# GpSimd makes both normalisations, VectorE copies the odd early parts, a projection is cut in halves between transposes

**Profile.** The page is one execution under the profiler, slowest core; times in us unless marked ns, Lnnn a source line. Parts: engine busy times, 40 slices in busy tenths (PEclk is TensorE's granted clock), DMA queues, the critical chain, the costliest instruction groups (busy, mean ns, idle before and its releaser), DMA issues.

```text
span 263.4 us, 7397 instructions
## 1 busy us (share of the span) xinstructions
PE 216.2 (82%) x2712; PEld 158.4 (60%) x2712; DVE 193.4 (73%) x535; ACT 180.6 (69%) x511; POOL 123.2 (47%) x123
## 2 busy tenths in 40 slices
PE   7886897797599879979989989786948499789963
PEld 7774675575377657657657767564426366456652
DVE  3442376686758798888888776687398999999970
ACT  1335778778557878968968878898555465478962
POOL 2800111115704555555565443535334494479993
PEclk9996899997979999999999999999789979799999
DMA  6632352863818538238129128141040000101111
GB/s 202 172 90 47 92 83 64 260 95 67 265 27 125 136 59 124 61 58 127 39 42 131 31 44 126 40 68 16 0 75 7 21 22 20 40 24 40 57 45 60
DMA packets 34019, 20.42 MB, mean 78 GB/s; under 512 B 12468, under 2 KB 33472, under 8 KB 33984
## 3 DMA queue, kind: packets, MB, share of 16 engines
q1 hardware_dynamic: 31936, 18.19, 33.5%
q10 hardware_dynamic: 2048, 1.77, 2.1%
HBM read 7.35 MB, written 2.10 MB: 36 GB/s over the span
## 4 chain that ended last, share of the span: by engine, by line
DVE 32%; PE 27%; SPq 12%; DMA 10%; issue 8%; ACT 7%; POOL 2%; ACTq 1%; DVEq 0%; POOLq 0%
PE bank L1053 11%; DVE hrn L1005 7%; DVE h_amax L988 6%; DMA oden<-oT 4%; SPq L260 4%; SPq L301 4%; PE bank L1126 3%; SPq L253 3%; DVE probT L821 2%; DMA fc_rows<-in_L_ffn_w_fc 2%; DVE xn L872 2%; DMA w_rows<-in_L_xattn_Wq 2%; PE bank L1157 2%; PE bank L1130 2%; PE s_banks L1110 1%
## 5 line engine op out<-in xcount | busy, mean ns | idle before, releaser
L444 ACT ACTIVATE p_late<-s_banks,negm 128x128 f32<-128x128 f32 x128 | 48.6, 379 | 20.3 <-DVE negm L813 20.3
L712 POOL TENSOR_TENSOR hq<-hrn,h_mag 128x1024 bf16<-128x1024 f32 x16 | 30.6, 1912 | 25.4 <-DVE hrn L1005 25.1
L811 DVE TENSOR_REDUCE negm<-s_banks 128x2 f32<-128x256 f32 x64 | 26.6, 416 | 21.5 <-PE s_banks L1110 20.9
L446 ACT ACTIVATE p_early<-s_banks,negm 128x64 f32<-128x64 f32 x128 | 42.4, 331 | 0.0
L1126 PE MATMUL bank<-ident_f,p_late 128*128 128x128 f32 x128 | 27.5, 297 | 16.5 <-DVE probT L821 14.6
L821 DVE COPY probT<-bank 128x256 f32<-128x256 f32 x64 | 26.8, 418 | 15.5 <-PE bank L1130 15.2
L1053 PE MATMUL bank<-cT,wT 128*128 128x256 f32 x128 | 33.7, 411 | 0.0
L1126 PEld LDWEIGHTS bank<-ident_f,p_late 128*128 128x128 f32 x128 | 13.5, 143 | 27.6 <-issue 25.5
L543 ACT ACTIVATE s_banks<-s_banks 128x512 f32<-128x512 f32 x32 | 18.0, 581 | 15.9 <-PE s_banks L1286 15.4
L1053 PEld LDWEIGHTS bank<-cT,wT 128*128 128x128 f32 x128 | 25.5, 209 | 3.3
L1157 PE MATMUL bank<-probT,V 128*32 128x128 f32 x512 | 21.5, 287 | 2.7 <-ACT probT L453 2.0
(11 more groups left out here) (124 smaller groups left out, 521.6 us busy)
## 6 DMA issues: line engine op xcount, KB each, us to landing
oden<-oT SPq DMA_DIRECT2D x64, 64.0 KB, 2.7
KQ<-full_kq SPq DMA_DIRECT2D x28, 128.0 KB, 4.0
VS<-full_v SPq DMA_DIRECT2D x64, 32.0 KB, 2.0
out<-full_kq SPq DMA_DIRECT2D x16, 128.0 KB, 1.7
cbuf<-in_ctx SPq DMA_DIRECT2D x6, 256.0 KB, 3.0
fc_rows<-in_L_ffn_w_fc SPq DMA_DIRECT2D x4, 256.0 KB, 4.3
X<-in_x SPq DMA_DIRECT2D x2, 512.0 KB, 5.3
pj_rows<-in_L_ffn_w_proj SPq DMA_DIRECT2D x4, 256.0 KB, 4.8
```

The source lines that it names most:

```text
L444: nc.scalar.activation(p_late[:, k // 2 % 2, g, :], s_banks[:, g, 0:P], ACT.Exp, bias=negm[:, k % 4, 0, u:u + 1])
L446: ins = nc.scalar.activation(p_early[:, k // 2 % 2, g, :], s_banks[:, g, P:P + HP], ACT.Exp, bias=negm[:, k % 4, 1, u:u + 1])
L712: nc.gpsimd.tensor_tensor(blocks(hq[par][:, :]), blocks(hrn[par][:, :]), spread(h_mag[par][:, :], HID // BLK), ALU.subtract)\
L811: V.tensor_reduce(negm[:, k % 4, 0, :], s_banks[:, g:g + 2, 0:P], axis=AX.X, op=ALU.max, negate=True)
```

**Old kernel.**

| | before |
|---|---|
| time, median of 3 runs | 264.12 us (263.88 to 264.42) |
| the profiled execution's own time | 265.24 us |
| its span | 263.4 us |
| TensorE matmul busy | 216.2 us (82%) |
| VectorE busy | 193.4 us (73%) |
| ScalarE busy | 180.6 us (69%) |
| GpSimd busy | 123.2 us (47%) |
| chain that ended last, largest shares | VectorE 32%, TensorE 27%, SyncE's queue 12%, DMA 10%, issue 8% |

**Task.**

```python
def block(x, ctx):                                # x, ctx: (16, 128, 256)
    n = layernorm(x)
    qh = (n @ Wq.T + bq).reshape(B, 16, 128, 16)
    kh = (ctx @ Wk.T + bk).reshape(B, 16, 128, 16)
    vh = (ctx @ Wv.T + bv).reshape(B, 16, 128, 16)
    a = softmax(causal(qh @ kh^T * 0.25))
    x = x + (a @ vh).reshape(B, 128, 256) @ Wp.T + bp
    h = quant_linear(layernorm(x), w_fc, b_fc)    # 256 -> 1024
    return x + quant_linear(gelu(h), w_proj, b_proj)

def block_quant(v):                               # both operands of quant_linear
    e = floor(log2(max(abs(v)) over 32 values))
    scale = 2 ** (e - 3)
    return round(v / scale) * scale
```

**Change tried.** GpSimd gets two new functions, which do what `norm1` did for pairs 2 to 7 and what the first part of `quantise` did for pairs 0 to 4; VectorE keeps the other pairs. VectorE makes the odd early copies in place of ScalarE. The projections to queries and values of the next pair are issued in two halves, the first between the two transposed blocks of a round. In the last pair the transposes of the third and fourth weight parts stand there. The statistics of pair i+2 are taken one round earlier, the weight exponents and roundings are spread over other rounds, and SyncE issues three groups of output moves instead of two ahead of the stacking of the next pair's rows.

```diff
--- before.py
+++ after.py
@@ -311,14 +311,14 @@
             def step(i, par, first, last):
                 if not first:
                     wait_out(i - 1)
-                    move_out(i - 1, range(2))
+                    move_out(i - 1, range(3))
                 if not last:
                     if not first:
                         sp.wait_ge(sm["s_done"], NW * i)
                         sp.wait_ge(sm["q_apart"], i)
                     stack_rows(i + 1, 1 - par)
                 if not first:
-                    move_out(i - 1, range(2, NG))
+                    move_out(i - 1, range(3, NG))
                 if not last:
                     if not first:
                         sp.wait_ge(sm["v_apart"], i)
@@ -327,8 +327,8 @@
                     load_ctx(i + 2, par)
                 if i < 2:
                     load_part(3 * i)
+                    load_part(3 * i + 1)
                     load_x(2 + i)
-                    load_part(3 * i + 1)
                     load_part(3 * i + 2)
                 if i == 2:
                     load_part(6)
@@ -447,13 +447,6 @@
                                                ACT.Exp, bias=negm[:, k % 4, 1, u:u + 1])
                 ins.then_inc(sm["exp_done"], 1)
 
-            def copy_early_odd(q):
-
-                act.wait_ge(sm["pt_copied"], 2 * q + 2)
-                nc.scalar.copy(probT[0:HP, q % 2, 1:NG:2, 0, :],
-                               t_bank[HP:P, 2 * P:4 * P].rearrange("p (u s) -> p u s", u=2))\
-                    .then_inc(sm["pe_moved"], 1)
-
             def invert(p):
 
                 act.wait_ge(sm["o_moved"], 128 * p + 128)
@@ -493,8 +486,6 @@
                 k = 2 * NW * i
                 exps(k)
                 exps(k + 1)
-                if not first:
-                    copy_early_odd(NW * i - 1)
                 if not last:
                     copy_tx(i + 1)
                     copy_proj(i + 1, 0)
@@ -506,7 +497,6 @@
 
                 exps(k + 2)
                 exps(k + 3)
-                copy_early_odd(NW * i)
                 copy_v(i, par)
                 if not last:
                     copy_proj(i + 1, 1)
@@ -515,7 +505,6 @@
 
                 exps(k + 4)
                 exps(k + 5)
-                copy_early_odd(NW * i + 1)
                 if not last:
                     copy_proj(i + 1, 2)
                 else:
@@ -524,7 +513,6 @@
 
                 exps(k + 6)
                 exps(k + 7)
-                copy_early_odd(NW * i + 2)
                 copy_out(i, 0)
                 if ahead(i):
                     copy_tc(i + 2)
@@ -544,7 +532,6 @@
                                          ACT.Gelu).then_inc(sm["gelu_done"], 1)
 
             gelu(0, 0)
-            copy_early_odd(NW * NPAIR - 1)
             copy_out(NPAIR - 1, 1)
 
             def copy_th(t, par):
@@ -593,6 +580,25 @@
             def power2(p):
                 pool.wait_ge(sm["eps2"], p + 1)
                 nc.gpsimd.tensor_tensor(rs2[:, :], ve2[:, :], neg_half[:, :], ALU.pow).then_inc(sm["pow2"], 1)
+
+            def normalise_in(p):
+
+                pool.wait_ge(sm["pow1"], p + 1)
+                pool.wait_ge(sm["tx_done"], p)
+                for b in range(2):
+                    nc.gpsimd.tensor_scalar(xn[:, b, :], X[:, bass.ds(2 * p + b, 1), :].rearrange("p o e -> p (o e)"),
+                                            mv1[:, b, 0:1], rs1[:, b:b + 1], ALU.subtract, ALU.mult)\
+                        .then_inc(sm["xn_ready"], 1)
+
+            def normalise_rows(p):
+
+                pool.wait_ge(sm["pow2"], p + 1)
+                if p:
+                    pool.wait_ge(sm["round2"], p)
+                for b in range(2):
+                    nc.gpsimd.tensor_scalar(xn2[:, b, :], X[:, bass.ds(2 * p + b, 1), :].rearrange("p o e -> p (o e)"),
+                                            mv2[:, b, 0:1], rs2[:, b:b + 1], ALU.subtract, ALU.mult)\
+                        .then_inc(sm["xn2_done"], 1)
 
             def round_rows(p):
 
@@ -661,19 +667,20 @@
             def step(i, par, first, last):
                 if i > 1:
                     normalise_a(i - 2)
+                values_apart(i, par)
                 if i > 2:
                     power2(i - 3)
-                values_apart(i, par)
+                    normalise_rows(i - 3)
                 if i > 1:
                     normalise_b(i - 2)
+                if ahead(i):
+                    power1(i + 2)
+                    normalise_in(i + 2)
                 if 2 <= i < 6:
                     round_off(2 * i - 4)
+                    round_off(2 * i - 3)
                 if i > 2:
                     round_rows(i - 3)
-                if ahead(i):
-                    power1(i + 2)
-                if 2 <= i < 6:
-                    round_off(2 * i - 3)
                 if not last:
                     queries_apart(i + 1, 1 - par)
                 else:
@@ -756,6 +763,8 @@
                     V.bn_stats(st1[:, b, :], X[:, bass.ds(2 * p + b, 1), :].rearrange("p o e -> p (o e)"))\
                         .then_inc(sm["bn1"], 1)
                 dve.wait_ge(sm["bn1"], 2 * p + 2)
+                if p:
+                    dve.wait_ge(sm["xn_ready"], 2 * p)
                 apart()
                 for b in range(2):
                     V.bn_aggr(mv1[:, b, :], st1[:, b, :]).then_inc(sm["ag1"], 1)
@@ -827,6 +836,9 @@
                 V.tensor_copy(probT[0:HP, q % 2, 0:NG:2, 0, :],
                               t_bank[0:HP, 2 * P:4 * P].rearrange("p (u s) -> p u s", u=2))\
                     .then_inc(sm["pe_copied"], 1)
+                V.tensor_copy(probT[0:HP, q % 2, 1:NG:2, 0, :],
+                              t_bank[HP:P, 2 * P:4 * P].rearrange("p (u s) -> p u s", u=2))\
+                    .then_inc(sm["pe_moved"], 1)
 
             by_group = [m.rearrange("p (g n t) -> p g n t", g=NG, n=2 * KC)
                         for m in (oden[0][:, :, :, :, :].rearrange("p g c b t -> p (g c b t)"),
@@ -859,6 +871,8 @@
                     V.bn_stats(st2[:, b, :], X[:, bass.ds(2 * p + b, 1), :].rearrange("p o e -> p (o e)"))\
                         .then_inc(sm["bn2"], 1)
                 dve.wait_ge(sm["bn2"], 2 * p + 2)
+                if p:
+                    dve.wait_ge(sm["xn2_done"], 2 * p)
                 apart()
                 for b in range(2):
                     V.bn_aggr(mv2[:, b, :], st2[:, b, :]).then_inc(sm["ag2"], 1)
@@ -872,6 +886,10 @@
                     V.tensor_scalar(xn2[:, b, :], X[:, bass.ds(2 * p + b, 1), :].rearrange("p o e -> p (o e)"),
                                     mv2[:, b, 0:1], rs2[:, b:b + 1], ALU.subtract, ALU.mult)\
                         .then_inc(sm["xn2_done"], 1)
+                block_maxima(p)
+
+            def block_maxima(p):
+
                 dve.wait_ge(sm["xn2_done"], 2 * p + 2)
                 flat = xn2[:, :, :].rearrange("p b e -> p (b e)")
                 V.tensor_reduce(x_amax[:, :], blocks(flat), axis=AX.X, op=ALU.max,
@@ -913,8 +931,8 @@
                 V.tensor_tensor(blocks(flat), blocks(flat), spread(mag, nb), ALU.add)\
                     .then_inc(sm["w_round"], 1)
 
-            EXPONENTS_AT = {(1, 0): 0, (1, 1): 1, (1, 3): 2, (2, 0): 3, (2, 1): 4, (2, 3): 5, (3, 3): 6, (4, 3): 7}
-            ROUNDED_AT = {(1, 1): 0, (1, 2): 1, (2, 0): 2, (2, 1): 3, (2, 2): 4, (3, 1): 5, (4, 1): 6, (5, 1): 7}
+            EXPONENTS_AT = {(1, 1): 0, (1, 3): 1, (2, 1): 2, (2, 3): 3, (3, 2): 4, (3, 3): 5, (4, 2): 6, (4, 3): 7}
+            ROUNDED_AT = {(1, 2): 0, (2, 0): 1, (2, 2): 2, (3, 0): 3, (3, 3): 4, (4, 0): 5, (4, 3): 6, (5, 0): 7}
 
             def weights_at(i, w):
 
@@ -943,8 +961,10 @@
                 maxes(k + 3)
                 copy_pt(k + 1)
                 copy_early_even(NW * i)
+                if ahead(i):
+                    stats1(i + 2)
                 if i > 2:
-                    quantise(i - 3)
+                    block_maxima(i - 3)
                 weights_at(i, 1)
 
                 maxes(k + 4)
@@ -954,8 +974,6 @@
                 copy_early_even(NW * i + 1)
                 if i > 2:
                     quantise_rest(i - 3)
-                if ahead(i):
-                    stats1(i + 2)
                 weights_at(i, 2)
 
                 if last:
@@ -965,8 +983,6 @@
                 maxes(k + 7)
                 copy_pt(k + 5)
                 copy_early_even(NW * i + 2)
-                if ahead(i):
-                    norm1(i + 2)
                 weights_at(i, 3)
                 if last:
                     stats2(i - 2)
@@ -1040,19 +1056,28 @@
                         ins = T.transpose(by_rows(c_bank(p), k, b), cbuf[par][:, b, P * k:P * k + P], ident_f[:, :])
                 ins.then_inc(sm["tc_done"], 1)
 
-            def project(p, t):
+            def project_half(p, t, c):
+
+                src = xnT if t == 1 else cT
+                for k in range(KC):
```

(33 more changed lines are left out.)

**Outcome.** The kernel now needs 1.7% more time.

The changed kernel takes 268.59 us (median of 4 runs, 267.61 to 269.05) against 264.0 us for the kernel before (263.13 to 264.42): a ratio of 1.0173, 95% interval 1.0132 to 1.0215. The interval lies wholly above 1, so it is slower, and the time is outside the range predicted.

The account below looks back on a forecast made before the run. No engine is free for long, so hand-over between engines was what is left to gain. Five pairs at 0.8 us and two at 0.2, less 0.4, make 4 us less: 260.0 us, between 256.5 and 264.0.

Parts of the forecast that it names:

- The pairs that get more weight work gain little: Fourth and fifth pairs: moved weight exponents and roundings cost VectorE 1.7 us, more than 1.1 saved; 0.2 us gain each.
- the 1.1 us that VectorE saves over the whole pair: VectorE per pair: loses normalisations of 1.23 and 1.54 us, gains four copies of about 0.41 us; 1.1 us less.
- Half a projection between the transposes gives 0.8 us a pair: TensorE, between a round's transposes: half a projection (0.95 us) fills waits for VectorE's copy; five pairs at 0.8 us.
- all 1.6 us a pair of such waits: TensorE's second transposes waiting for VectorE's copy: 6.4 us in four pairs; at most 11.2 us gain over seven pairs.
- The 0.4 us to be lost in the last stretch: Last stretch: VectorE gets one copy more, costing 0.4 us.
- GpSimd has the room: GpSimd: four 256-wide operations may take about 2 us a pair; it has room, results wanted a round or more later.
- The way to be slower: VectorE, needing GpSimd's normalised rows and making an extra copy each round, delays row maxima 0.5 us a pair: 268 us; slower 0.16.

**Why the prediction was wrong.**

It forecast 260.0 us, from 0.8 us of gain in each of five pairs, laid above all to half a projection between the transposes, and 0.2 us in each of the two pairs that get more weight work, less 0.4 us at the end; 268.6 us was measured.

**The main cause.** VectorE comes late to the row maxima of the fourth round in three pairs, because three things fell on one place between the third and fourth rounds: the exponents and magnitudes of the rows (x_exp and x_mag), those of a weight part that the change put behind them in two of the pairs (w_exp and w_mag), and GpSimd operations that ran beside them and made these short operations long. The fourth rounds of the fourth, fifth and sixth pairs took 10.19, 10.18 and 6.37 us in place of 4.81, 4.81 and 4.80. With the weight work at its old places and GpSimd's roundings of the weights issued later they took 4.87 each, and the same kernel was at 0.9775 of the kernel before instead of 1.0173. Either repair alone brought it to 0.988.

**The pairs that get more weight work gain little: the term that failed.** It was set at 0.2 us of gain each; they lost 4.0 and 4.4 us (20.4 and 20.0 to 24.4). The work itself was sized well, at 1.7 us a pair. What was wrong was to set it against the 1.1 us that VectorE saves over the whole pair. A round waits for what VectorE does before that round's maxima, and the copies and normalisations saved lie in other rounds. When only the weight work was moved to its new places, in the kernel before, the two fourth rounds already grew by 3.3 and 1.8 us, 0.8 of it in each because one short operation was held up by GpSimd there too. That was a long execution of its kernel, so the two sizes are rough.

**VectorE's short operations cost their 0.17 us: taken for granted, and wrong.** With GpSimd at work beside them x_exp, x_mag, w_exp and w_mag took 0.86, 0.98, 0.53 and 0.94 us. That is 3.31 us for some 0.67, all ahead of the same maxima. When only GpSimd's two roundings were moved, the first two fell to 0.16 and 0.17 us. The sixth pair, with no weight exponents there, shows the price by itself: 6.37 against 4.86 us.

**That a late VectorE costs no more than it is late: assumed without a word, and wrong too.** TensorE sat idle for 3.6 us, and after it the granted clock was 0.59; four matmuls of the output projection took 1.82 us in place of 1.03. The clock cost 1.7 us of that round, and 1.1 us of the same round with GpSimd's roundings moved (TensorE busy 5.97 us at a clock of 0.86, and 4.87 at 1.00 a pair later).

**Half a projection between the transposes gives 0.8 us a pair: the sum was about right, the way was not.** With the halves alone the kernel was at 0.9813 of the kernel before (0.9746 to 0.988), some 5 us of 264 where 4 were expected of five pairs. The second rounds fell from 4.78 to 3.92 us, as the trace of before promised. But in the fourth to sixth pairs the third and fourth rounds grew, VectorE being late there, and the pair as a whole gained 0.2 or 0.3 us. The prediction gave all 1.6 us a pair of such waits to two halves; they fell from 6.4 to 4.5 us over four pairs, which is 0.5 a pair. Most of the gain came in the third and the seventh pair and behind the start of the eighth, so that the total fits is in part luck. In the changed kernel the five pairs that were to gain 0.8 us each changed by 1.7, -1.4, 4.7, -0.8 and 1.0 us (a gain is positive), which is 5.2 us together. The 0.4 us to be lost in the last stretch did not show: from the start of the eighth pair to the end both kernels took 98.6 us.

**GpSimd has the room: right in the sum, wrong in what it means.** Its two normalisations were put at about 2 us a pair and took 4.9 (four operations of 1.22). It stayed at 57% busy and VectorE waited at most 0.2 us for the normalised rows. But GpSimd's busy time is time in which VectorE's short operations can be held up. It also pushed the roundings to where x_exp and x_mag stand: with the normalisations back on VectorE, those two were short again.

**The way to be slower was named with the right size (268 us) and half the mechanism.** It had the row maxima late by 0.5 us in every pair, as VectorE waits for GpSimd's results and makes an extra copy of 0.43 us at each round's end. The row maxima were indeed late, but in three pairs and for the reasons above. The changed kernel with both repairs has the extra copy and GpSimd's normalised rows too, and is 2.3% faster than the kernel before.

**What to carry to other kernels.**

Set moved work against the one stretch in which it falls, between two waits of the engine that binds, and not against a saving spread over the period; then count whether the stretches of several engines' moved work meet there. Before work goes to GpSimd, look at which VectorE scalar operations will run beside it. When one of 16 columns takes a GpSimd operation's length and ends with it, move one of the two in its program. Here this alone took the ratio from 1.017 to 0.988, but it wasn't free: the moved roundings then held up w_exp and w_mag in the next pair's first round (1.04 and 0.97 us), so check the new neighbours as well. When a gain is read from waits, compare the whole period and not the one round, as the next engine may take the gain back. When an idle stretch of TensorE grows to some microseconds, compare the same matmuls after it before and after the change, as the loss may be larger than the wait.

**What the runs showed of the hardware.**

- VectorE scalar operations of 0.16 to 0.17 us on 16 columns that began beside a running GpSimd operation ended 0.02 to 0.03 us after it, whichever it was (subtraction with a broadcast operand, rearranging copy), and took up to 1.04 us. One that began 0.04 us before GpSimd's copy took 0.17. Reductions of 0.68 us and copies out of PSUM (0.42 us) were not lengthened.
- GpSimd's scalar operation with two operands per partition took 1.22 us for 256 columns, while the one with two constants took 0.62 us for 512: four times as long an element.
- TensorE's granted clock fell after waits for VectorE of 3.64 us (the changed kernel, fourth and fifth pair) and of 2.22 and 2.14 us (fourth pair, with GpSimd's roundings moved and with the normalisations back on VectorE), and stayed at 1.00 after waits of 0.7 us in many rounds and of 1.06 to 1.50 us in the fourth rounds of four kernels. After a wait of 1.76 us, with the new places alone, it fell in the fourth pair (0.79 over the round) and stayed at 1.00 in the fifth, so what tips it over isn't settled by these runs.
